# First group's four batches and its scan before everything else, the range branch turned round, first parts over ACT's DMA queue

### What is the reference?

```python
ig = (gi @ igate_w.T + igate_b).transpose(0, 2, 1)
fg = (gi @ fgate_w.T + fgate_b).transpose(0, 2, 1)
log_f = log_sigmoid(fg); cs = cumsum(log_f, axis=-1)
log_D = where(tril, cs[..., :, None] - cs[..., None, :], -inf) + ig[..., None, :]
max_log_D = max(log_D, axis=-1, keepdims=True)
C = (q @ k.T / sqrt(64)) * exp(log_D - max_log_D)
h = (C / (maximum(abs(C.sum(-1)), exp(-max_log_D)) + 1e-6)) @ v
x = x + layernorm_per_head(h) * out_w
x = x + fp8_gemm(layernorm(x), kernel, input_scale, kernel_scale) + bias
```

### What was edited?

Four batches, not six, are normalised, turned and gated before the scan; batches 4 and 5 follow beside it. The loads on SP's queue are put in another order, with `w_ffn` earlier, and the blank image is written in two halves with a semaphore each. The first parts are stored and those of batch 0 loaded by ACT's queue (`store_parts(act, ZERO)`, `load_parts(act, ZERO)`); batch 1's are loaded by SP's. DVE, not POOL, makes the two subtractions of the first parts. POOL, not DVE, copies `own_rows`. DVE splits weight chunks 0 to 2 ahead of the branch and chunk 3 in slot 0; POOL rounds all four, and `whole_weights` is gone; `bias_rows` goes to slot 1. The branch now tests `narrow`, so that the slots with `wide_z` False stand in the If and the others in the Else. Some of PE's filler matmuls (`keep_clock`) are moved or gone, and in the slots DVE's norm statistics come one slot later. The later groups' parts stay on SP's queue.

```diff
         def slots_by_range(eng, slot):
-            with eng.If(eng.value_load(wide[0:1, 0:1].bitcast(i32)) > 0):
+            with eng.If(eng.value_load(narrow[0:1, 0:1].bitcast(i32)) > 0):
+                slots(slot, False)
+            with eng.Else():
                 slots(slot, True)
-            with eng.Else():
-                slots(slot, False)
...
         def weight_scratch(c):
-            return (x1[:, (c + 1) % 2, i, :] for i in range(2))
-
-
-        N_FFN_W_SET, N_WHOLE_SET = ROUNDING * (C - 1), SPLITTING + ROUNDING
-        N_POOL_SET, N_FIRST_SET, N_SCAN_SET = 2, 11, 12
+            if c % 2 == 0:
+                return (x1[:, 1, i, :] for i in range(2))
+            tiles = g_sb[:, 1, :, :, :].rearrange("p t c w -> p t (c w)")
...
+        def scan_rest(queue, eng, b):
+            queue.wait_ge(*high_set.of(b))
+            if b.follows(GROUP):
+                queue.wait_ge(*parts_set.of(b - GROUP))
+            eng.tensor_tensor(rest[:, :], am[:, b.k // GROUP % 2, :], parts[:, 0, :], ALU.subtract).then_inc(rest_set.sem, 1)
+
+        def parts_low(queue, eng, b):
+            queue.wait_ge(*middle_set.of(b))
+            eng.tensor_tensor(parts[:, 2, :], rest[:, :], parts[:, 1, :], ALU.subtract).then_inc(parts_set.sem, 1)
+
+        def store_parts(queue, b):
+            g = b.k // GROUP % 2
+            if not b.follows(2 * GROUP):
+                queue.wait_ge(blank_in[g], 16)
+            queue.wait_ge(*parts_set.of(b))
+            if b.follows(2 * GROUP):
+                for last in range(1, PART_RING + 1):
+                    before = b - (GROUP + last)
+                    queue.wait_ge(parts_in[before.k % PART_RING], before.count(32, 32, PART_RING))
+            queue.dma_start(key_parts[g, :, :, :, :].rearrange("j h n s -> (j h) n s"), parts[:, :, 0:S]).then_inc(parts_stored, 16)
+            for to, at, n in ((0, 0, S), (S, Q, Q), (S + Q, 3 * Q, Q)):
+                queue.dma_start(own_columns(g, to, n), parts[:, :, S + at:S + at + n]).then_inc(parts_stored, 16)
+
+        def load_parts(queue, b):
+            r, g, j = b.k % PART_RING, b.k // GROUP % 2, b.k % GROUP
+            queue.wait_ge(parts_stored, b.count(N_PARTS, N_PARTS, GROUP))
+            if not b.follows(PART_RING):
+                queue.wait_ge(own_set, PART_RING)
+                queue.wait_ge(part_set, N_PART_SET)
+                queue.wait_ge(blank_in[b.k], 16)
+            if b.follows(PART_RING):
+                queue.wait_ge(*args[3].of(b - PART_RING))
+            queue.dma_start(arg_keys[KEY_ROWS, r, :], key_parts[g, j, :, :, :].rearrange("h n s -> (h n) s")).then_inc(parts_in[r], 16)
+            queue.dma_start(arg_queries[QUERY_ROWS, r, :, :].rearrange("p h s -> p (h s)"),
+                         image(g, j)).then_inc(parts_in[r], 16)
...
-            def blank():
-                sp.wait_ge(part_set, N_PART_SET)
-                for g in range(2):
-                    sp.dma_start(query_parts[g, :, 0:PARTS * NH * SPAN].rearrange("j (p n) -> p j n", p=PARTS),
-                                 arg_queries[QUERY_ROWS, 0, :, :].rearrange("p h s -> p (h s)").unsqueeze(1).broadcast_to([PARTS, GROUP, NH * SPAN])).then_inc(blank_in, 16)
...
+            def blank(g):
+                sp.wait_ge(own_set, g + 1)
+                sp.dma_start(query_parts[g, :, 0:PARTS * NH * SPAN].rearrange("j (p n) -> p j n", p=PARTS),
+                             arg_queries[QUERY_ROWS, g, :, :].rearrange("p h s -> p (h s)").unsqueeze(1).broadcast_to([PARTS, GROUP, NH * SPAN])).then_inc(blank_in[g], 16)
...
             sp.dma_start(w_gates[:, :, :, :], gate_w).then_inc(gate_w_in, 16)
-            for col, s in ((0, s_in), (1, s_k)):
-                sp.dma_start(sc[:, col:col + 1], s.partition_broadcast(P)).then_inc(scales_in, 16)
+            sp.dma_start(own_rows[Q:ROWS, :], c_own).then_inc(own_rows_in, 16)
             begin_x(Batch(1))
+            begin_x(Batch(2))
             begin_keys(Batch(0))
-            begin_x(Batch(2))
+            begin_x(Batch(3))
             begin_keys(Batch(1))
             sp.dma_start(b_if[:, :], gate_b).then_inc(scan_consts_in, 16)
             sp.dma_start(gsel[:, :, :], c_gsel).then_inc(scan_consts_in, 16)
-            sp.dma_start(own_rows[Q:ROWS, :], c_own).then_inc(scan_consts_in, 16)
-            begin_x(Batch(3))
             begin_keys(Batch(2))
             begin_keys(Batch(3))
+            for col, scale in ((0, s_in), (1, s_k)):
+                sp.dma_start(sc[:, col:col + 1], scale.partition_broadcast(P)).then_inc(scales_in, 16)
+            sp.dma_start(w_ffn[:, :, :], ffn_w.rearrange("(c p) f -> p c f", p=P)).then_inc(ffn_w_in, 16)
             begin_x(Batch(4))
+            blank(0)
             begin_x(Batch(5))
+            load_c(ZERO)
+            begin_x(Batch(6))
             begin_keys(Batch(4))
-            sp.dma_start(w_ffn[:, :, :], ffn_w.rearrange("(c p) f -> p c f", p=P)).then_inc(weights_in, 16)
-            sp.dma_start(b_ffn[:, :], bias.partition_broadcast(P)).then_inc(weights_in, 16)
-            sp.dma_start(w_out[:, :], out_w.partition_broadcast(P)).then_inc(weights_in, 16)
-            begin_keys(Batch(5))
-            for index in range(EARLY, EARLY + 3):
-                begin_x(Batch(index))
-            load_c(ZERO)
-            blank()
             sp.wait_ge(first_zeroed, 1)
             load_first(ZERO)
-            begin_x(Batch(EARLY + 3))
-            store_parts(ZERO)
-            for index in range(PART_RING):
-                load_parts(Batch(index))
-            for index in range(EARLY, RING):
-                begin_keys(Batch(index))
+            begin_keys(Batch(5))
+            begin_x(Batch(7))
+            blank(1)
+            begin_keys(Batch(6))
+            load_parts(sp, Batch(1))
+            load_c(Batch(1))
+            sp.dma_start(w_out[:, :], out_w.partition_broadcast(P)).then_inc(weights_in, 16)
+            begin_x(Batch(8))
+            begin_keys(Batch(7))
+            load_first(Batch(1))
+            load_c(Batch(2))
+            sp.dma_start(b_ffn[:, :], bias.partition_broadcast(P)).then_inc(weights_in, 16)
+            begin_x(Batch(9))
...
             def slot(m, wide_z):
-                if m.k == -3:
-                    keep_clock(4096, y_ps)
                 if live(m + 3):
                     arg(m + 3, 0)
...
-            for index in range(EARLY):
+            for index in range(GROUP):
                 for i in range(2):
                     turn_round(Batch(index), i)
-                if index >= 1:
-                    gates(Batch(index - 1))
-                if index == GROUP:
-                    scan_rows(ZERO)
-            gates(Batch(EARLY - 1))
-            pe.wait_ge(*gates_kept.of(Batch(EARLY - 2)))
+                if index >= 2:
+                    gates(Batch(index - 2))
+            gates(Batch(GROUP - 2))
+            gates(Batch(GROUP - 1))
+            scan_rows(ZERO)
+            pe.wait_ge(dve_set, N_IDENT_SET)
             keep_clock(3072, turn_ps)
+            for i in range(2):
+                turn_round(Batch(GROUP), i)
+            keep_clock(2048, turn_ps)
             scan_turn(ZERO)
-            keep_clock(4096, turn_ps)
+            for i in range(2):
+                turn_round(Batch(GROUP + 1), i)
+            keep_clock(2048, turn_ps)
+            gates(Batch(GROUP))
+            gates(Batch(GROUP + 1))
             slots_by_range(pe, slot)
...
+                elif b.k == 1:
+                    act.wait_ge(ffn_w_set, N_FFN_W_SET)
...
-            for index in range(EARLY + 2):
-                if index < EARLY:
+            for index in range(GROUP + 1):
+                if index < GROUP:
                     x_logs(Batch(index))
                     x_rstds(Batch(index))
-                if 1 <= index <= EARLY:
+                if index >= 1:
                     norm_apply(Batch(index - 1), 0)
-                if index == GROUP + 2:
-                    keep_gates(Batch(index - 3))
-                for i in range(2):
-                    if index >= 2:
+                if index >= 2:
+                    for i in range(2):
                         keep_turned(Batch(index - 2), i)
-                if index >= 3 and index != GROUP + 2:
-                    keep_gates(Batch(index - 3))
-                if index == GROUP + 2:
-                    scan_abs(ZERO)
-                    scan_exp(ZERO)
-                    scan_relu(ZERO)
-                    scan_log(ZERO)
+                if index == GROUP:
+                    keep_gates(Batch(0))
+            for i in range(2):
+                keep_turned(Batch(GROUP - 1), i)
+            for index in range(1, GROUP):
+                keep_gates(Batch(index))
+            scan_abs(ZERO)
+            scan_exp(ZERO)
+            scan_relu(ZERO)
+            scan_log(ZERO)
+            x_logs(Batch(GROUP))
+            x_rstds(Batch(GROUP))
             parts_high(ZERO)
+            norm_apply(Batch(GROUP), 0)
```

(206 more changed lines are left out.)

9 lines of the change are left out of this document (removed).

### What did one profiled run look like?

One profiled execution on the slowest core, in us unless ns is written; L12 is line 12 of the kernel. 1 busy time (PEld: TensorE's weight loads), 2 busy tenths in 40 slices (PEclk: granted clock), 3 DMA queues, 4 the chain that ended last, 5 costly groups with the idle time before them and its releaser, 6 DMA issues.

```text
span 279.5 us, 10159 instructions; the slowest of 8 cores (273.3 to 279.5 us)
## 1 busy us (share of the span) xinstructions
PE 214.3 (77%) x3963; PEld 141.7 (51%) x3978; DVE 225.4 (81%) x554; ACT 164.8 (59%) x394; POOL 181.1 (65%) x164
## 2 busy tenths in 40 slices
PE   0069660086598789999979899987999999987385
PEld 0055420042476566667656666755666766654131
DVE  1988613999928789999898989879898999999943
ACT  1068830244077678968887795866656647645150
POOL 8360040299094698687688769759879797779700
PEclk9999997559689999999999999999999999999959
DMA  5998894696216747988858669657466536323013
GB/s 130 296 338 212 254 329 127 168 311 192 72 46 182 206 116 225 287 232 247 261 202 257 188 206 245 202 187 196 141 193 215 175 118 198 108 94 123 2 75 150
DMA packets 19179, 52.48 MB, mean 188 GB/s; under 512 B 3832, under 2 KB 6008, under 8 KB 19128
## 3 DMA queue, kind: packets, MB, share of 16 engines
q1 hardware_dynamic: 19128, 51.79, 60.5%
HBM read 41.72 MB, written 10.06 MB: 185 GB/s over the span
## 4 chain that ended last, share of the span: by engine, by line
PE 45%; DVE 27%; issue 14%; ACT 8%; DMA 4%; POOL 1%; DVEq 1%; SPq 0%; ACTq 0%; POOLq 0%
PE work L685 10%; PE y L734 7%; PE qk L651 5%; DVE bn L1160 4%; PE turn L572 3%; ACT zq L983 2%; PE work L664 2%; PE y L732 2%; DMA x_sb<-in_x 2%; PE work L698 2%; PE y L712 2%; PE turn L585 2%; DVE dec L1194 2%; PE arg L631 2%; DVE o_sb L1295 2%
## 5 line engine op out<-in xcount | busy, mean ns | idle before, releaser
L398 POOL TENSOR_TENSOR x<-x,w_out 128x512 f32<-128x512 f32 x30 | 43.0, 1434 | 2.1
L393 POOL TENSOR_TENSOR x<-x,h_r 128x512 f32<-128x512 f32 x30 | 32.4, 1080 | 18.3 <-DVE x L1245 14.5
L685 PEld LDWEIGHTS work<-c_first,dec 128*64 128x64 f32 x512 | 32.4, 137 | 11.8 <-issue 11.7
L685 PE MATMUL work<-c_first,dec 128*64 128x65 f32 x512 | 36.5, 224 | 2.3 <-DVE carry L1201 1.4
L651 PE MATMUL qk<-qT,kT 64*64 64x128 f32 (+1 forms) x1024 | 29.4, 253 | 10.2 <-DVE dec L1194 10.2
L685 PE MATMUL work<-c_sb,dec 128*64 128x65 f32 x512 | 36.8, 224 | 0.5 <-issue 0.5
L403 POOL TENSOR_TENSOR x<-x,o_sb 128x512 f32<-128x512 f32 x29 | 36.8, 1288 | 0.0
L651 PEld LDWEIGHTS qk<-qT,kT 64*64 64x64 f32 x1024 | 25.1, 136 | 16.3 <-issue 13.3
L837 ACT ACTIVATE dec<-arg 128x384 f32<-128x384 f32 x64 | 30.5, 477 | 4.8 <-PE arg L634 4.8
L685 PEld LDWEIGHTS work<-c_sb,dec 128*64 128x64 f32 x512 | 32.4, 138 | 0.6 <-issue 0.6
L1160 DVE BATCH_NORM_STATS2 bn<-x_sb 128x6 f32<-128x512 f32 x32 | 21.4, 685 | 11.9 <-issue 10.5
(11 more groups left out here) (169 smaller groups left out, 555.4 us busy)
## 6 DMA issues: line engine op xcount, KB each, us to landing
c_sb<-in_ctx SPq DMA_DIRECT2D x16, 520.0 KB, 7.3
x_sb<-in_x SPq DMA_DIRECT2D x16, 512.0 KB, 6.8
kT<-in_keys SPq DMA_DIRECT2D x16, 512.0 KB, 7.8
o_sb<-in_x SPq DMA_DIRECT2D x16, 512.0 KB, 5.4
out<-o_sb SPq DMA_DIRECT2D x15, 512.0 KB, 3.5
c_first<-in_ctx SPq DMA_DIRECT2D x32, 130.0 KB, 5.4
arg_queries<-query_parts SPq DMA_DIRECT2D x16, 144.0 KB
query_parts<-arg_queries SPq DMA_DIRECT2D x2, 576.0 KB
```

Of the source, the lines that this page charges most:

```text
L393: eng.tensor_tensor(h, h, h_r[:, t * NH:(t + 1) * NH].unsqueeze(2).broadcast_to([P, NH, DH]), ALU.mult).then_inc(h_normed[t].sem, 1)
L398: eng.tensor_tensor(h, h, w_out[:, :], ALU.mult).then_inc(h_scaled[t].sem, 1)
L685: last = mm(work_ps[rows, u, c * W:(c + 1) * W], heads_dec[:, slot * Q:(slot + 1) * Q], src, start=True, stop=True)
```

### What were the times without the change?

| what | value |
|---|---|
| time, median of 3 runs | 282.66 us (281.55 to 284.79) |
| profiled execution | 281.26 us, its span on the slowest core 279.5 us |
| spans of the 8 cores | 273.3 to 279.5 us |
| busy over the span: DVE, PE, POOL, ACT | 81%, 77%, 65%, 59% |
| DMA share, 7 to 42 us, by stretches of 7 us | 0.94, 0.99, 0.88, 0.88, 0.94 |
| DVE busy, 35 to 42 and 42 to 49 us | 1.09 and 2.26 us of 7 |
| PE busy, 42 to 56 us | 0.00 us of 14 |
| PE busy, 120 to 160 us | 37.00 us of 40 |
| granted PE clock, 42:49, 49:56, 56:63, 63:70, 70:80 us | 0.70, 0.50, 0.59, 1.00, 0.66 |
| granted PE clock, 80 to 240 us | 1.00 |

### What was predicted before the run?

Bound by its prologue until slot work fills the engines; scan, branch and rounding terms sum to 17 to 26 us, less 4 us, a gain of about 17 us: 266 us, range 257 to 276 us.

### Faster or slower?

New time over old: 1.093, so slower.

The changed kernel took 310.15 us (median of 4 runs, 307.46 to 311.17), the kernel before beside it 283.51 us (281.55 to 284.79). The ratio is 1.093, with a 95% interval of 1.083 to 1.103: 9.3% slower. The profiled execution spans 307.9 us on its slowest core, 301.6 to 307.9 us over the cores, where those of before span 273.3 to 279.5 us.

The account below looks back on a forecast made before the run.

Parts of the forecast that it names:

- Once full, each batch was to cost the same in both kernels: In the filled slots: DVE and PE busy nearly always, equal batch cost, so batch 0's first decay matrix, 72.10 us before, counts.
- The sum: Prologue chain to batch 0's first decay matrix: three pieces giving 17 to 26 us, less 4 us, about 17 us gain.
- the split: DVE's remaining weight split: some 1.6 us off chunk 3's rounding gain, and again part of the 4 us taken off.
- the rounding: Chunk 3's whole rounding on DVE, 60.64 to 70.93 us: 10.3 us goes to POOL, less some 1.6 us for the split.
- The scan was to come 4 to 6 us earlier: Prologue: with four batches ahead, two 512 KB loads and two batches of each engine's work leave the scan's path, 4 to 6 us.
- The fetch of the Else side: DVE's idle 10.03 us at the branch, 36.50 to 46.60 us: turned branch and work placed ahead cut 5 to 10 us.
- The parts' wait for their store: Parts ready at 39.46 us, stored at 44.40 us behind the blank image: 4.9 us should mostly vanish, not added.
- POOL's roundings: Strongest counter-case: POOL's four roundings and copies end late, PE waits for weights, branch still costs 10 us; time 284 us.

### Why was the prediction wrong?

It forecast 266 us, and the changed kernel took 310.15 us against 283.51 us.

**Once full, each batch was to cost the same in both kernels.** This is the step that failed, and the main cause of the outcome lies here. The change makes DVE's statistics and moments of x one slot later in the repeated slots, and that alone is enough for the whole loss: the kernel before with only these three lines changed took 310.0 us, and the changed kernel with only these three lines taken back took 285.72 us.

The mechanism is two engines that each run their steps in order. In ACT's slot the logarithm of x's variance (`x_logs`) of a batch eight ahead stands in front of the exponent (`decay`) of the batch at hand and of the reciprocal deviation `r` (`m_rstds`) that the previous batch's norm ahead of the FFN needs on DVE. DVE makes the moments for that `x_logs` between the two decay matrices of its own slot, and a few steps later it needs that `r`. Made a slot early, the moments are there when ACT comes. Made in the same slot, ACT first waits for DVE (26.3 us in 6 waits between 80 and 210 us, none in the kernel before) and then DVE for ACT (19.8 us in 6 waits, 1.7 us before). DVE stood 3.75 to 3.92 us in each of five slots, and the cost from batch 2 to batch 8 was 3.4 to 3.7 us a batch. PE waited 14.1 us for the late exponents. The step from one decay matrix to the next, from batch 5's second to batch 6's first, grew from 7.85 us (136.43 to 144.28) to 12.63 us (151.52 to 164.15). PE's granted clock was 0.87 to 0.90 between 80 and 200 us, where it had been 1.00; with the three lines taken back it was 1.00 again from 120 us on. How much of the cost is the clock's wasn't separated.

The Trainium skill, "PSUM — Partial Sum Buffer", section "Engine vs sequencer instructions", says that ScalarE's and VectorE's queues are strictly first in, first out; the traces agree: ACT's `decay` never passes the `x_logs` that waits. The diff showed this move in three lines of many. The sum was worked out from the prologue's rows alone, and the lines in the slots, which run up to sixteen times, got no term.

**The sum itself.** Its three terms, 4 to 6, 5 to 10, and 10.3 less 1.6 us, add up to 17.7 to 24.7 us and not to 17 to 26, and the split was taken off twice. That is small beside what follows. Of this gain at batch 0's first decay matrix 4.8 us came (72.10 to 67.27): DVE entered the slots 3.7 us later than before (50.26 against 46.60 us, its idle time at the branch included), and needed 8.5 us less from there to the matrix. The terms of the scan and the branch so came to a loss of 3.7 us together. The stretch behind them got shorter by about what the rounding was to give, 8.7 us, but the bias rows and two splits had left it too; DVE's waits took the rest back.

**The scan was to come 4 to 6 us earlier with four batches ahead of it.** It came no earlier: PE's scan matmuls start at 30.08 us, 29.93 us before. Less stood in its way than the prediction read. These are the scan's first steps on PE and DVE in the kernel before:

```profile
29.93 1.08 PE L605 MATMUL scan<-g_part,gsel 128*32 128x128 f32 x32 [0.50 <-ACT g_part L831]
33.49 0.68 DVE L1303 TENSOR_TENSOR_SCAN ncs<-z_abs,z_relu 32x256 f32<-32x256 f32 x1 [2.46 <-ACT z_abs L909]
```

Batch 5's turn on PE stood behind the scan already, at 30.94 us, and DVE, with batch 5's statistics long made, stood idle for 2.46 us ahead of it. Only batch 4's turn (27.33 to 28.42 us) was in front on PE. What its removal gave was lost again at the start. POOL now copies the own rows (5.44 us) and clears the queries (5.21 us) while DVE sets up the gate weights and normalises. DVE's timeline in the changed kernel:

```profile
6.38 2.65 DVE L1135 COPY w_c<-w_gates 128x64 f32<-128x64 f32 x1
9.07 2.69 DVE L1136 TENSOR_TENSOR w_c<-w_gates,w_c 128x64 f32<-128x64 f32 x1
11.79 1.29 DVE L1193 BATCH_NORM_STATS2 bn<-x_sb 128x6 f32<-128x512 f32 x2
...
13.72 3.51 DVE L1220 TENSOR_SCALAR q_nat<-x_sb,r,nb 128x512 f32<-128x512 f32 x1
```

And POOL's beside it:

```profile
6.24 5.44 POOL L1505 CAST arg_queries<-own_rows 48x3072 bf16<-48x3072 f32 x2 [4.32 <-DMA own_rows<-in_c_own]
11.74 5.21 POOL L1507 MEMSET arg_queries<- 64x6144 bf16 x1
```

The same three DVE steps took 0.21, 0.23 and 0.55 us in the kernel before. The second and the third end at 11.76 and 17.23 us, just behind POOL's copies (11.68 us) and its memset (16.95 us), and the statistics between them keep their 1.29 us. The first transpose on PE so starts at 17.38 us, 15.54 us before. The kernel before shows the same with another step: its copy of the identity (`ident_bf`) on DVE took 2.67 us and ended at 8.91 us, just behind POOL's memset of the queries (8.83 us), and took 0.23 us in the changed kernel, where no such work of POOL ran beside it. No run took POOL's work away to isolate it; the cause is read from these rows. "Advanced Engine Details and Errata" of the Trainium skill, section "VectorE Performance Modes", says that DVE's second SBUF port is shared with GpSimd, so that instructions of GpSimd and DVE instructions in a two-port mode block each other. Its table of modes gives copy and `tensor_scalar` such a mode and `tensor_tensor` none. By that rule the copy and the `tensor_scalar` can wait, and the trace agrees (2.65 and 3.51 us). The `tensor_tensor` would not, but took 2.69 us; here the measurement decides.

**The fetch of the Else side was to cost 5 to 10 us at the branch.** The idle time was of the Else side: with the branch turned alone, DVE's gap went from 10.48 us to 0.42 us. That it was a fetch isn't shown. As a term of the sum it was wrong: that kernel took 283.37 us, 1.000 times the one before (0.995 to 1.005), though its first decay matrix came 6.3 us earlier. By batch 8 that lead was gone: 167.67 us against 167.41 us.

**10.3 us of rounding were to leave DVE.** They did, and DVE then waited for others. PE stood from 32.6 to 43.03 us for batch 4, whose normalisation on DVE (42.11 us) stands behind its steps on the parts, and the granted clock was 0.50 from 40 to 50 us and 0.53 from 60 to 70 us. ACT stood 3.8 us in two waits for PE's turns of batches 4 and 5, and DVE waited 11.0 us in three waits, between 30 and 70 us, for ACT's reciprocal deviations of x.

**The parts' wait for their store was to vanish, beside the path.** It did, from 4.94 to 0.08 us. But the parts were ready later, at 42.18 us and not at 39.46 us. A difference between the queues that move them isn't shown: with the statistics early, the kernel took 1.011 times the one before with ACT's queue and 1.018 times with SP's, with overlapping intervals.

**POOL's roundings were named as what could eat the gain, if they ended too late.** They didn't. POOL's last rounding ended at 82.87 us, and no wait of PE or DVE for it is listed. The kernel got slower by another way, which was not among those named.

**Where the lead of the start went.** With the statistics early the changed kernel leads by 5.5 us at batch 0, by 1.5 us at batch 2, and is 1.4 us behind at batch 8. Part of it can be read. In that kernel the bias rows now stand in DVE's slot 1, between batch 1's two decay matrices:

```profile
81.57 0.93 DVE L1181 TENSOR_SCALAR z_bf<-b_ffn,s_out_inv 96x512 f32<-96x512 bf16 x1
...
84.17 0.68 DVE L1185 TENSOR_TENSOR b_parts<-v_tmp,b_parts 32x512 bf16<-32x512 f32 x1
84.88 0.96 DVE L1227 TENSOR_TENSOR dec<-qk,dec 128x768 f32<-128x768 f32 x1
```

PE then stands for 3.50 us, until batch 1's second decay matrix is made at 85.84 us, and its granted clock is 0.74 from 80 to 90 us. From batch 1's first matrix to its second it takes 10.6 us, 6.5 us before. That the bias rows cause this is read from the order of the rows and wasn't tried alone. The kernel with only the branch turned has no such rows in slot 1 and loses its 6.3 us too, with a clock of 0.68 from 90 to 100 us and of 0.83 from 140 to 150 us, where the kernel before had 1.00. Of the 6.3 us, 3.7 go between batch 2's two decay matrices (7.7 us apart, 4.1 before). PE stood there for 3.6 us for which the profile names nothing, in the middle of one group of matmuls (`gates`) inside which the program has no wait. What causes that gap, and so what takes this lead away, stays open.

### What carries over to other kernels?

In a software pipeline of engines that run in order, how far ahead a step is made is a quantity of its own: look up, for each moved step, what its consumer has standing behind it. A late statistic of a batch eight ahead still held the batch at hand, since its consumer stood in front of steps that DVE and PE were waiting for. Read the lines inside the repeated slot first and the prologue second, and test a prologue's gain by the time of a late batch, not of the first.

### What wasn't expected of the hardware

With the slots that run in the Else side, DVE was idle for 10.48 us at the branch in the kernel before, and for 0.42 us when the same slots stood in the If.

DVE's copy of 64 elements a partition took 2.65 us and its sum of two such operands 2.69 us beside POOL's copies, and its 512-element scale 3.51 us beside POOL's memset, where they took 0.21, 0.23 and 0.55 us in the kernel before; the statistics of x kept 1.29 us for two.
